# A two-layer graph network kernel: six of eight groups of x loaded turned, sums in fewer visits, columns by transposes, nine products of zeros in front

## What was changed

Only x of groups 0 and 1 is turned by TensorE; x of groups 2 to 7 is loaded turned, and x of groups 2 to 4 is loaded a second time in its plain layout, each behind a converted chunk. The loads of the identity, of x and of w0 stand ahead of the first chunk. Group 0's sums are taken in seven visits with the products and weight folds between them, at other places than before; the products of groups 4 to 7 are spread anew, and only groups 1 to 3 have sums taken ahead. The columns come from four whole transposes of the copied sums, which VectorE then adds up from PSUM, where eight products with a two-column matrix stood (128x2, two instructions each). VectorE takes the layer 0 products at other places. TensorE begins with nine 128x512 bf16 products of zeros into bank S, whose results nothing reads. The diff, cut to its core:

```diff
-TURN_BEHIND = {1: [2, 3], 2: [4], 3: [5], 4: [6], 5: [7], 8: [8], 9: [9]}
-PRODUCT_BEHIND = {1: [2], 2: [3], 3: [4], 4: [5], 5: [6], 6: [7]}
-FOLD_AT, MAXIMA_AT, BIAS_AT = 7, 10, 12
-LATER = {0: (4, 5, 6), 1: (7,)}
-AHEAD = 6
+TURNED = 2
+AHEAD = {1: 6, 2: 6, 3: 6}
...
-        x_turned = {g: quarter(4, g - EARLY) for g in range(EARLY, GROUPS)}
+        x_turned = {g: quarter(3 if g < EARLY else 4, g - (TURNED if g < EARLY else EARLY)) for g in range(TURNED, GROUPS)}
...
-        L0_BANK = {g: {5: acc0, 6: work}.get(g, [L4, L5]) for g in range(GROUPS)}
+        L0_BANK = {g: work if g == 6 else [L4, L5] for g in range(GROUPS)}
...
+            sp.dma_start(ident[:, :], ident_d).then_inc(S["ident_in"], 16)
+            sp.dma_start(x_in[0], xtile[0]).then_inc(x_got[0], 16)
+            sp.dma_start(w0[:, :], w0T).then_inc(S["w0_in"], 16)
             load(0, 0)
-            sp.dma_start(x_in[0], xtile[0]).then_inc(x_got[0], 16)
-            sp.dma_start(ident[:, :], ident_d).then_inc(S["ident_in"], 16)
-            sp.dma_start(w0[:, :], w0T).then_inc(S["w0_in"], 16)
...
-            pool.dma_start(x_in[2], xtile[2]).then_inc(x_got[2], 16)
-            pool.dma_start(comb[:, :], comb_d).then_inc(S["comb_in"], 16)
-            pool.dma_start(x_in[3], xtile[3]).then_inc(x_got[3], 16)
+            for g in (2, 3):
+                pool.dma_start(x_turned[g], xT[g]).then_inc(xT_got[g], 16)
             for dst, src in ((ws_r, wsT), (wb_r, wbT), (wc_r, wc), (bc_r, bcol)):
                 pool.dma_start(dst, src).then_inc(S["raw_in"], 16)
             pool.dma_start(biasb[:, :], bcomb[0:1, :].broadcast_to((P, D))).then_inc(S["bcomb_in"], 16)
-            pool.dma_start(x_in[4], xtile[4]).then_inc(x_got[4], 16)
-            for g in range(EARLY, GROUPS):
+            for g in range(4, GROUPS):
                 pool.dma_start(x_turned[g], xT[g]).then_inc(xT_got[g], 16)
+            for g in range(TURNED, EARLY):
+                pool.wait_ge(S["mask_ready"], (g - 1) * CHUNKS + CHUNKS + 2)
+                pool.dma_start(x_in[g], xtile[g]).then_inc(x_got[g], 16)
...
-                if g == EARLY - 1:
+                if g == 3:
+                    act.wait_ge(S["l0_ready"], 2 * EARLY)
+                if g == 4:
                     act.wait_ge(S["l0_ready"], 2 * GROUPS)
...
+            nc.vector.memset(spare[:, 0:IW // 2], 0.0).then_inc(S["zeros_set"], 1)
...
-                nc.vector.tensor_copy(sdeg[:, :], L1_BANK[1][:, 0:2 * TPG]).then_inc(S["comb_taken"], 1)
+                turned = T[:, :].rearrange("p (k q r) -> p k r q", q=4, r=SREP)[:, :, 0:TPG, :]
+                nc.vector.tensor_reduce(sparts[:, :].rearrange("p (k r) -> p k r", r=TPG), turned, AX.X, ALU.add
+                                        ).then_inc(S["comb_taken"], 1)
                 dve.wait_ge(S["comb_taken"], g + 1)
-                sv = sdeg[:, :].rearrange("p (k c) -> p c k", c=2)
-                nc.vector.scalar_tensor_tensor(out=scol[:, :], in0=sv[:, 1, :], scalar=0.0, in1=sv[:, 0, :],
+                parts = sparts[:, :].rearrange("p (k r) -> p k r", r=TPG)
+                nc.vector.tensor_reduce(ssum[:, :], parts[:, :, 0:3], AX.X, ALU.add).then_inc(S["ssum_ready"], 1)
+                dve.wait_ge(S["ssum_ready"], g + 1)
+                nc.vector.scalar_tensor_tensor(out=scol[:, :], in0=parts[:, :, 3], scalar=0.0, in1=ssum[:, :],
                                                op0=ALU.is_gt, op1=ALU.mult).then_inc(S["scol_ready"], 1)
...
             take_l0(0, 1)
             dve.wait_ge(S["wprod_ready"], 1)
             nc.vector.tensor_copy(wnsum[:, :], acc0[0][:, 0:D]).then_inc(S["wprod_taken"], 1)
+            take_xT(2)
+            take_xT(3)
             for e in range(1, 4):
-                take_xT(2 * e)
-                take_xT(2 * e + 1)
                 take_l0(e, 0)
                 take_l0(e, 1)
...
+            take_l0(4, 0)
...
+            take_l0(4, 1)
...
                 chain(g)
-                for n in LATER.get(g, ())[:1]:
-                    take_l0(n, 0)
-                    take_l0(n, 1)
+                if g == 0:
+                    take_l0(5, 0)
+                    take_l0(5, 1)
+                elif g == 1:
+                    take_l0(7, 0)
+                    take_l0(7, 1)
+                neighbour_scale(g)
+                if g == 0:
+                    take_l0(6, 0)
                 split_x1(g)
+                if g == 0:
+                    take_l0(6, 1)
                 take_l1(g)
-                for n in LATER.get(g, ())[1:]:
-                    take_l0(n, 0)
-                    take_l0(n, 1)
-                neighbour_scale(g)
...
             def columns(g):
-                if g == 0:
-                    pe.wait_ge(S["comb_in"], 16)
                 for k in range(TPG):
                     pe.wait_ge(S["srow_ready"], g * TPG + k + 1)
-                    last = mm(L1_BANK[1][:, 2 * k:2 * k + 2], srow[:, k * P:(k + 1) * P], comb[:, :], start=True, stop=True)
+                    last = nc.tensor.transpose(T[:, k * P:(k + 1) * P], srow[:, k * P:(k + 1) * P], ident[:, :])
                 last.then_inc(S["comb_ready"], 1)
...
-                    if j == 0:
-                        pe.wait_ge(S["l0_taken"], 2 * 5 + 2)
...
-                    if p == 1 and g in LATER:
-                        pe.wait_ge(S["l0_taken"], 2 * LATER[g][0] + 2)
+                    if p == 1 and g < 2:
+                        pe.wait_ge(S["l0_taken"], 12 if g == 0 else 16)
...
+            pe.wait_ge(S["zeros_set"], 1)
+            zeros = spare[:, 0:IW // 2].bitcast(BF16)
+            for _ in range(WARM):
+                mm(Sb[:, :], zeros[:, 0:P], zeros[:, :], start=True, stop=True)
             turn_x(0)
             turn_x(1)
             layer0_products(0)
             layer0_products(1)
             row_sums()
-            for c in range(CHUNKS):
-                neighbour_sums(0, c * CT, (c + 1) * CT)
-                for n in TURN_BEHIND.get(c, ()):
-                    turn_x(n)
-                for n in PRODUCT_BEHIND.get(c, ()):
-                    layer0_products(n)
-                if c == FOLD_AT:
-                    fold_weights()
-                if c == MAXIMA_AT:
-                    sum_maxima()
-                if c == BIAS_AT:
-                    fold_bias()
+            neighbour_sums(0, 0, 4)
+            turn_x(2)
+            turn_x(3)
+            layer0_products(2)
+            layer0_products(3)
+            neighbour_sums(0, 4, 10)
+            for n in range(4, 8):
+                layer0_products(n)
+            neighbour_sums(0, 10, 16)
+            fold_weights()
+            neighbour_sums(0, 16, 20)
+            sum_maxima()
+            layer0_products(8)
+            layer0_products(9)
+            neighbour_sums(0, 20, 26)
+            fold_bias()
+            neighbour_sums(0, 26, JT)
             for g in range(GROUPS):
                 if g >= 1:
-                    neighbour_sums(g, AHEAD * CT, JT)
+                    neighbour_sums(g, AHEAD.get(g, 0) * CT, JT)
+                if g == 1:
+                    layer0_products(14)
+                elif g >= 2:
                     row_0(g - 1, (0,))
                 columns(g)
-                if g >= 1:
+                if g == 0:
+                    for n in range(10, 13):
+                        layer0_products(n)
+                elif g == 1:
+                    row_0(0, range(TPG))
+                    layer0_products(15)
+                    pe.wait_ge(S["l0_taken"], 14)
+                else:
                     row_0(g - 1, (1, 2, 3))
-                for n in LATER.get(g, ()):
-                    layer0_products(2 * n)
-                    layer0_products(2 * n + 1)
-                if g == 1:
-                    pe.wait_ge(S["l0_taken"], 2 * 6 + 2)
-                elif g >= 2:
                     pe.wait_ge(S["own_ready"], TPG * (g - 1))
                 lower = TPG * g
                 kept = lower - 2 if g >= 1 else 0
                 for j in range(kept):
                     aggregate_row(work, g, j, j == 0, False)
-                if g + 1 < GROUPS:
-                    neighbour_sums(g + 1, 0, AHEAD * CT)
+                if g + 1 in AHEAD:
+                    neighbour_sums(g + 1, 0, AHEAD[g + 1] * CT)
                 turn_x1(g)
+                if g == 0:
+                    layer0_products(13)
                 for j in range(kept, lower):
                     aggregate_row(work, g, j, j == 0, False)
                 for k in range(TPG):
@@ -779,7 +799,6 @@
                         y_of(lower + k)
                         last = aggregate_row(work, g, lower + k, False, k == TPG - 1)
                     last.then_inc(S["row_ready"], 1)
...
```

More of the change, by code:

```diff
@@ L51 @@
 SREP = 32
+WARM = 9
 BN = 6
@@ L106, in build @@
         ident = sb("ident", [P, P], F32)
-        comb = sb("comb", [P, 2], F32)
         xs = sb("xs", [P, JT * SREP], BF16)
@@ L110, in build @@
         srow = sb("srow", [P, IW], F32)
```

(31 more changed lines are left out.)

## The computation

```python
# layer 0
s = adj_f @ node_feats[:, 0]
has_neigh = jnp.sum(adj_matrix, axis=1) > 0
s = jnp.where(has_neigh, s, jnp.zeros_like(s))
neigh_term = s[:, None] * jnp.sum(w_neigh, axis=1)[None, :]
return jax.nn.relu(node_feats @ w_self.T + neigh_term)
...
# layer 1
deg = jnp.sum(mask, axis=1, keepdims=True)
agg = mask @ x / jnp.maximum(deg, 1.0)
self_f = x @ W_self + b_self
nb_f = agg @ W_nb + b_nb
out = jnp.concatenate([self_f, nb_f], axis=-1) @ W_comb + b_comb
return jax.nn.relu(out)
...
x = _layernorm(x + _L0_gnn_ref(...), axis=-1)
x = _layernorm(x + _L1_gnn_ref(x, ...), axis=-1)
```

## The kernel as it stood

| | us or share |
|---|---|
| time, median of 3 runs (lowest, highest) | 366.87 (365.89, 367.62) |
| the profiled execution: time / its span | 365.51 / 363.7 |
| TensorE busy | 343.8 (95%), 2822 matmuls |
| VectorE busy | 203.8 (56%) |
| ScalarE busy | 165.4 (45%) |
| chain that ended last | TensorE 87%, VectorE 7%, ScalarE 2%, DMA 2% |

### One profiled run, no edit

The page is one execution under the profiler, slowest core; times in us unless marked ns, Lnnn a source line. Parts: engine busy times, 40 slices in busy tenths (PEclk is TensorE's granted clock), DMA queues, the critical chain, the costliest instruction groups (busy, mean ns, idle before and its releaser), DMA issues.

```text
span 363.7 us, 6963 instructions
## 1 busy us (share of the span) xinstructions
PE 343.8 (95%) x2822; PEld 273.0 (75%) x2822; DVE 203.8 (56%) x756; ACT 165.4 (45%) x205; POOL 12.5 (3%) x24
## 2 busy tenths in 40 slices
PE   2999798799999999999999999999999999999993
PEld 1766484576867867876986788678886888888882
DVE  3335893884956736616803660367015999560965
ACT  2335876969868556576473655200011224220200
POOL 8000000000000000000000110000000000000000
PEclk9999999999999999999999999999999999999998
DMA  7999999999998949996994696000000111301010
GB/s 269 402 393 410 410 407 376 382 414 367 395 398 296 368 113 324 370 302 218 359 333 183 206 336 213 3 0 2 2 0 2 56 62 59 117 13 48 30 59 29
DMA packets 23456, 79.31 MB, mean 218 GB/s; under 512 B 2705, under 2 KB 3361, under 8 KB 23425
## 3 DMA queue, kind: packets, MB, share of 16 engines
q1 hardware_dynamic: 21456, 72.16, 53.3%
q0 software_dynamic: 1968, 6.71, 5.0%
HBM read 74.67 MB, written 4.19 MB: 217 GB/s over the span
## 4 chain that ended last, share of the span: by engine, by line
PE 87%; DVE 7%; ACT 2%; DMA 2%; issue 1%; SPq 0%; DVEq 0%
PE work L678 39%; PE acc L678 11%; PE L L729 7%; PE L L678 6%; PE L L614 6%; PE S L660 4%; PE T L729 2%; PE T L678 2%; PE S L678 2%; PE T L671 2%; DMA w<-w0T_dram 2%; ACT mask L232 1%; PE T L714 1%; DVE yhl L309 1%; PE acc L628 1%
## 5 line engine op out<-in xcount | busy, mean ns | idle before, releaser
L678 PE MATMUL work<-yhl,mask 128*128 128x256 f16 x1312 | 147.0, 273 | 0.0
L678 PEld LDWEIGHTS work<-yhl,mask 128*128 128x128 fp8e4 x1312 | 128.4, 98 | 16.4
L232 ACT ACTIVATE mask<-arena 128x1024 fp8e4<-128x1024 int32 x95 | 97.8, 1054 | 43.9 <-DMA arena<-adjT_dram 43.7
L678 PE MATMUL acc<-yhl,mask 128*128 128x256 f16 x384 | 44.6, 273 | 1.0 <-DVE yhl L309 1.0
L678 PEld LDWEIGHTS acc<-yhl,mask 128*128 128x128 fp8e4 x384 | 37.0, 99 | 7.9 <-issue 2.5
L405 DVE TENSOR_TENSOR x1T_lo<-T,x1T_hi 128x512 f16<-128x512 f32 x8 | 5.5, 692 | 64.2 <-ACT x1T_hi L238 64.2
L232 ACT ACTIVATE mask<-mask 128x1024 fp8e4<-128x1024 int32 x33 | 33.7, 1053 | 8.7 <-DMA mask<-adjT_dram 8.7
L276 ACT ACTIVATE mask<-mask,shift,rstd 128x256 f32<-128x256 f32 x20 | 10.4, 589 | 38.8 <-DVE shift L561 38.8
L238 ACT CAST x1T_hi<-T 128x512 f16<-128x512 f32 x8 | 4.7, 585 | 49.7 <-PE T L714 49.7
L412 DVE SCALAR_TENSOR_TENSOR yhl<-L,yhl 128x256 f16<-128x256 f32 x24 | 10.2, 424 | 25.4 <-ACT yhl L244 25.4
L614 PE MATMUL L<-w,x0T 128*128 128x256 f32 x80 | 21.1, 415 | 2.2 <-DVE x0T L303 1.3
(11 more groups left out here) (139 smaller groups left out, 360.8 us busy)
## 6 DMA issues: line engine op xcount, KB each, us to landing
arena<-adjT_dram SPq DMA_DIRECT2D x95, 512.0 KB, 6.2
mask<-adjT_dram SPq DMA_DIRECT2D x33, 512.0 KB, 7.9
mask<-xtile_dram POOLq DMA_DIRECT2D x7, 512.0 KB, 8.8
out_dram<-mask SPq DMA_DIRECT2D x10, 256.0 KB, 2.0
mask<-xT_dram POOLq DMA_DIRECT2D x3, 512.0 KB, 22.1
mask<-xtile_dram SPq DMA_DIRECT2D x1, 512.0 KB, 4.4
mask<-wc_dram POOLq DMA_DIRECT2D x1, 512.0 KB, 14.9
out_dram<-spare SPq DMA_DIRECT2D x2, 256.0 KB, 2.0
```

Of the source, the lines that this page charges most:

```text
L232: nc.scalar.activation(mask8[:, o:o + CT * IW], stage[slot_of(n)], ACT.Sign, saturate=False).then_inc(S["mask_ready"], 1)
L678: last = mm(dst, mask8[:, o:o + P], yhl[:, (2 * j + part) * D:(2 * j + part + 1) * D], start=(clear and part == 0), stop=(stop and part == ...
```

## Expected

Adjacency loads were taken to pace the kernel until TensorE is full from about 82 us to the end. Gains of 3.4 + 2.0 = 5.4 us, taken as 5.0, gave 361.9 us, range 359.5 to 365.0 in 8 cases of 10.

## Timing with the edit

The kernel now needs 1.5% less time.

The changed kernel took 360.92 us (median of four runs, 360.44 to 361.46) against 366.44 us for the kernel before in the same session: ratio 0.9846, 95% interval 0.9816 to 0.9876. It is faster by about 5.5 us. The traced execution took 360.97 us with a span of 359.2 us, where the traced one of before took 365.51 us with a span of 363.7: the two traces differ by 4.5 us, and this is what they can explain.

What follows compares the result with a forecast made beforehand.

Steps and rivals of the forecast that it cites:

- The sum: Whole kernel: 3.4 us gained up to group 1's layer 1 plus 2.0 us from later column steps, 5.4; 5.0 taken off.
- The front's term: Group 1's layer 1 products, begun at 81.83 us before, would begin near 78.3, paced by adjacency loads: 3.4 us gained.
- Thereafter TensorE is full.: From group 1's layer 1 to the end TensorE has no gaps, so the 3.4 us gained earlier stays.
- The rival named in the prediction: Groups 2 and 3: three added x loads delay masks, TensorE waits, 368.7 us; slower by over 0.5% got chance 0.05.
- The later groups: Six later column steps on TensorE shrink from 0.83 us to about 0.5 us each: 2.0 us less.
- The first delay: Group 0: weight work on VectorE holds the copy of the sums until 44.10 us; moving folds forward brings it near 42.0.
- Three batches of products fewer ahead of x1: Group 0: three layer 0 batches of 1.78 us stay instead of six; layer 1 starts near 56 us, not 58.8.
- The column step on VectorE: The new column step costs VectorE some 0.7 us more, estimated from its 0.69 us copies of 128x512.
- The zeros: At the start, products of zeros run while TensorE waits for the first loads; worth nothing behind the loads' pace.

Runs made afterwards that it cites:

- front alone: The changed kernel with columns by two-column products and sums taken ahead in groups 1 to 7, both as before the change: 363.84 us, ratio 0.989 to before.
- later-group parts alone: The kernel before, with only columns by four transposes and a reduce, and sums taken ahead for groups 1 to 3 alone: 363.13 us, ratio 0.9865.

## Afterwards

### Why the prediction was right

The kernel went from 366.44 to 360.92 us, and the traces show 4.5 us of the 5.5. The main cause is twofold. About 2.7 us is TensorE time in groups 3 to 7: the neighbour sums are brought into columns by four transposes in place of eight two-column instructions (0.44 us a group against 0.83), and a group's sums are taken in one visit of 32 products in place of 12 early and 20 later (1.84 us against 1.95, and 0.15 less in the turning of x1 behind it). With these parts alone put into the kernel before, the stretch from group 2's layer 1 to the end took 255.9 us against 258.8; the kernel took 363.13 us, where the kernel before took 367.99 in the same session. The other traced 1.8 us is the front: group 2's layer 1 starts at 103.13 us instead of 104.91. With the front alone changed it starts at 103.22 and the kernel takes 363.84 us. The last 1 us of the timed difference is that the traced execution of the kernel before was 0.9 us faster than its median (365.51 against 366.44), while the changed kernel's traced one was at its median (360.97 against 360.92). Why the executions of the kernel before spread from 365.89 to 369.91 us isn't shown.

**The sum, 3.4 us at the front and 2.0 us in the later groups, less a little: 5.0 us.** The total came out in part by luck: both terms were mis-sized, in opposite directions. The traces give 1.8 us for the first and 2.7 for the second.

**The front's term, 3.4 us.** (The start forecast for group 1's layer 1, 78.3 in place of 81.83, gives 3.5.) It began at 79.17: 2.66 us gained. The forecast counted from the start of chunk 25 in the kernel before, 52.96 us, at one chunk per 1.28 us and 1.3 us more for the second load of x. The pace and the 1.3 came true: seventeen chunks from 53.87, where chunk 25 began in the changed kernel, give 76.9 for chunk 42, and it was converted at 76.86. The step that was wrong is the start. Both kernels with the old front began chunk 25 at 52.96, and the six with the new one, which loads the identity, x and w0 ahead of the first chunk, at 53.48 to 54.77. In the changed kernel 0.5 of the 0.9 us is there at chunk 15 (40.70 against 40.20).

**"Thereafter TensorE is full."** In the traced execution it wasn't: group 2's x1T_hi stands behind the conversion of chunk 59, which began at 100.82, TensorE waited 0.78 us, and 0.9 us of the 2.66 was given back. With the early sums kept for all groups it waited 0.85 us. In the four other traces with the new front it didn't wait, though three of them load x just as the changed kernel does; chunk 59 was converted anywhere from 99.99 to 101.42. So the step holds or fails with how the loads fall in an execution. The rival named in the prediction was that the three added loads of x make TensorE wait in groups 2 and 3, for up to 7 us. A wait there is real but small, 0.78 us in one place, and that the added loads cause it isn't shown: with the load of x for group 3 moved behind the chunks that group 2 needs, chunk 59 came at 100.38, inside the range of the others, and the kernel took 360.96 us.

**The later groups.** The prediction counted only the columns, at 0.33 us in each of six groups. It left out the visits, though the diff has them. With the sums of all later groups again in two visits the stretch takes 258.2 us, 2.1 more than with one: 0.52 us in each of groups 4 to 7. Of these, 0.11 are the visit itself and 0.15 the turning of x1. The other half, 0.26, is what a long visit hides: under 1.84 us of sums VectorE finishes closing the last row (1.66 us) and has its copies ready, so the transposes run at 0.44 us; under the short visit they wait for the copies and take 0.70. Behind a long visit the old column products take 0.79 us, near their 0.83: VectorE's copies don't hold them. Eight in 0.79 us is one every 99 ns, though only two columns stream, and four transposes in 0.44 us is one every 110 ns: half the instructions take about half the time. The Trainium skill, in "TensorE: Matmul & The Clock Gate", section "LDWEIGHTS (loading the stationary operand)", says that the time of a load of the stationary operand goes with its columns; by its formula 128 columns take 107 ns, an estimate. The spacing of 99 and 110 ns agrees with that in size, but one such load is recorded as 192 ns for the old products and 140 for the transposes, and no run here separates the load from the rest of the instruction.

**The first delay, the copy of group 0's sums.** Forecast near 42.0 us, measured 42.34 (44.10 before). The other traces with the new front have it from 42.34 to 44.40; the latest is one in which VectorE's bias fold still stood before it. (Group 0's sums are taken in six visits of TensorE, not in the seven named with the change.)

**Three batches of products fewer ahead of x1.** ScalarE's wait of 3.40 us for group 0's turned x1 is gone. Layer 1 of group 0 was forecast near 56 us and began at 57.07. The missing us is a slower clock: TensorE was idle for 1.70 and 1.28 us while VectorE finished x1, the granted clock was then 0.50 of full speed from 55 to 57 us, which is the lower of its two levels (1.2 and 2.4 GHz), and the eight products at 53.99 took 3.28 us. In the kernel with the two-column products, where the clock stayed at 1.00, the same eight took 1.89 us and that layer began at 55.79, as forecast. No trace shows a cost at the end: without the zeros the clock held too and the layer began at 56.93, yet group 1's began later (79.94), because it waits for the loads in both.

**The column step on VectorE, taken as 0.7 us more.** Wrong by a misread slice: the reduce reads 64 elements a partition, not 512, and takes 0.23 us, with 0.17 for the second one, where a copy of 0.17 stood. That is 0.23 us more. The error was pessimistic and off the path after group 0.

**The zeros, taken as worth nothing.** Right, as far as the runs show: without them the kernel took 361.2 us, against 360.92 for the changed kernel and 360.96 for one with the zeros and one load moved, in the same session as the 361.2; TensorE reached the sums of w at 11.02 us against 11.04.

### What to carry to other kernels

When an early stage is made faster, look for the next chunk whose load stands between two stages, and do so for each later stage: in two of six traces such a chunk took 0.9 us of the gain back one group on, and in four it didn't. So don't read such a wait, or that it is gone, from one trace. When the order of the first loads changes, don't carry a chunk's start over from the old trace: here it moved by 0.5 to 1.8 us. Price short instructions by their number, not by the columns they stream, and see which other engine a longer block of work gives time to catch up; two small savings gave 2.7 us together and 0.6 and 1.2 us apart. Products of zeros ahead of the work gained nothing here: the first real product could have started while they ran, and its pace didn't reach the end.

### What the hardware showed that was not expected

The granted clock fell in some executions and not in others for nearly the same code. In the changed kernel it was 0.57 on the mean from 54 to 58 us; in the one without zeros it was 1.00 there, though TensorE's idle times just before were the same in both, 1.70 us and then 1.28 and 1.27:

```profile
54.00:58.00 4.00, 4.00 (x13) 2.59 (x12) 2.51 (x4) 4.00 (x6) 0.00 (x0) 0.57 1.03 408
```

```profile
54.00:58.00 4.00, 3.34 (x17) 2.33 (x18) 3.40 (x8) 3.78 (x6) 0.00 (x0) 1.00 1.03 410
```

(The columns are the stretch, its length, busy us and count of PE, PEld, DVE, ACT and POOL, the granted clock, the DMA share and GB/s; first the changed kernel, then the one without zeros.) In the kernels with the later-group parts alone and with the front alone the clock was 0.72 from 44 to 50 us, where TensorE has products to do without waits for data; in the first of them layer 1 of group 0 began 0.7 us later. That fits a part of the spread of the kernel before: its three executions with a mean granted clock of 0.981 had spans of 367.5, 367.8 and 368.1 us, against 364.1 to 366.5 at 0.992 to 0.997. But 364.1 to 366.5 is a spread of 2.4 us at nearly one clock, and kernels with the new front lost nothing at 0.981: without the zeros 359.7 us, against 359.0 to 360.0 at 0.991 and 0.992. None of the three slower executions was traced, so that the slower clock falls on the path to the end in the kernel before is a guess.
